# GpSimd splits the gate, up and down weights in pieces of 256 columns

## The chip, the cores and the metric

The kernel runs on one core of a Trainium2 chip. The metric is device time in microseconds for one execution. It is measured three times, and the median counts.

Five engines work side by side, each on its own queue and in the order of that queue: TensorE (PE, with its weight loads as PEld), VectorE (DVE), ScalarE (ACT), GpSimd (POOL) and SyncE (SP, which here only starts transfers). They wait for each other by semaphores.

## What is computed

Four batches of 1024 tokens, 128 features wide, in float32. Each batch goes through an attention block and then a mixture of experts, both between layer norms:

```python
x = x + layernorm(attention(layernorm(x)))
x = x + layernorm(ffn(layernorm(x)))

# attention: q, k, v = x @ W + b; causal scores; softmax over the whole
# (rows and columns) score matrix of a batch; weights @ v
m = max(scores over both axes); e = exp(scores - m); w = e / sum(e over both axes)

# ffn: 8 experts of 176 hidden features, the 2 best of a token weighted, plus a shared one of 352
hg = einsum('th,ehi->eti', xf, wg); hu = einsum('th,ehi->eti', xf, wu)
eo = einsum('eti,eih->eth', silu(hg) * hu, wd)
y  = einsum('te,eth->th', wdense, eo)
shared = silu(xf @ swg) * (xf @ swu) @ swd
return y + shared
```

The experts and the shared part together have 8 x 176 + 352 = 1760 hidden features. So the gate weights and the up weights are each one matrix of 128 x 1760, and the down weights are 14 chunks of up to 128 rows by 128 columns (13 full ones and one of 96 rows).

## The kernel before

**Precision.** TensorE multiplies in a format (`F32R`) that is shorter than float32. Where accuracy matters, an operand is split in an upper part `X_h` (a copy, rounded) and a lower part `X_l` (the operand minus the upper part). A product is then three matmuls: upper by upper, upper by lower, lower by upper (`split3`, lines 283 to 287). The weights are split once, at the start:

- gate: GpSimd copies `Wg_s` to `Wg_h` (128 x 1760, line 409), waits for that copy, and subtracts to get `Wg_l` (line 410);
- up: ScalarE makes `Wu_h` (line 1008), GpSimd subtracts to get `Wu_l` (line 415);
- down: VectorE first takes the mean of each row out of `Wd_s` (`centre_down`, lines 1077 to 1079; the tile is a view of `WS`), ScalarE makes `Wd_h` (lines 1012 and 1013), and GpSimd subtracts in two halves (`lower_down`, line 418): 7 chunks (896 columns), and later 6 chunks and the last one (768 columns, and 96 x 128).

In the trace `Wg_s` and `Wu_s` bear the name `work`, and `Wd_s` the name `WS`.

**Order.** Each engine's program is written out by hand. Batch 0's attention runs first and alone, with the loading and splitting of the weights beside it. After it, `body(b)` is run for b = 1 to 4: it interleaves the ffn of batch b-1 (28 steps of a gate, an up and a down projection) with the attention of batch b. The change touches only the first part, before `body(1)`.

**GpSimd's queue in the first part**, in order: constants; `pow_ln1` for batch 0; `key_products` twice (line 398, products of the normalised input with a vector, which VectorE sums and turns into `cs`); the copy and the subtraction of the gate weights; the subtraction of the up weights; `pow_attention(0, 0)` (lines 384 and 372, the reciprocal root for the layer norm of the attention's first half); the first half of the down weights; `pow_ln2(0, 0)` (lines 390, 372, 392); `pow_attention(0, 1)`; the second half of the down weights; `pow_ln2(0, 1)`; then `pow_ln1(1, ...)` and the key products of batch 1.

**VectorE's queue in the first part**: layer norm statistics of batch 0; `yT` (line 1112, lower parts of the transposed input); `key_terms` (line 1128 sums `OT` to `cs`, line 1129 adds and scales `cs`, a tile of 128 x 8); `keys` twice (line 1117, `KK_l`, lower part of the keys); 12 times `shift` (line 1134, the negative maximum of a score unit's rows), with `values` in between; `maximum`, `scale_values` (line 1156, `VP<-V,fac`), `epsilon` (lines 1162 and 1163), `centre_down`, `x1(0, 0)` (line 1170), `ln1_variance(1, 0)` (lines 1097 to 1107), `x1(0, 1)`, and so on.

**TensorE** in the first part: transposes, the key products in `SC`, then 12 score units (lines 553 to 557), of which the first waits for `KK_l`, then the attention's output and its transposes, with some matmuls whose result nobody reads (`fill`, line 759), and the first gate and up projections, which wait for `wgu_split` to be 2.

**ScalarE** in the first part: `KK_h` (line 867), the exponentials (line 882), `Wu_h`, evacuations and squares (line 819), `Wd_h`, and the normalised tiles (line 843).

Of the kernel before, what the change touches and what calls it, by code (L numbers as in the profile page):

```python
# [8 lines left out]
P = 128  # L9
# [7 lines left out]
FF = ROUTED + SHARED  # L17
# [20 lines left out]
F32 = mybir.dt.float32  # L38
F32R = mybir.dt.float32r
BF16 = mybir.dt.bfloat16  # L40
ALU = mybir.AluOpType
# [33 lines left out]
def sandwich(nc, x, Wq, bq, Wk, bk, Wv, bv, gate_w, wg, wu, wd, swg, swu, swd, out):  # L75
    ctx = ExitStack()
    with ctx:
        def sb(name, shape, dt=F32):
            return ctx.enter_context(nc.sbuf_tensor(name, shape, dt))

        def sem(name):
            return ctx.enter_context(nc.semaphore(name))
# [21 lines left out]
        Wd_s = WS[:, :, :].rearrange("p c t -> p (c t)")[:, 0:NC * P].rearrange("p (c h) -> p c h", h=P)  # L104
        Wg_h, Wg_l = sb("Wg_h", [P, FF], F32R), sb("Wg_l", [P, FF], F32R)
        Wu_h, Wu_l = sb("Wu_h", [P, FF], F32R), sb("Wu_l", [P, FF], F32R)
        Wd_h, Wd_l = sb("Wd_h", [P, NC, P], F32R), sb("Wd_l", [P, NC, P], F32R)
# [59 lines left out]
        Wg_s, Wu_s = work[:, 0:FF], work[:, FF:2 * FF]  # L167
# [41 lines left out]
        wgu_split = sem("wgu_split")  # L209
# [138 lines left out]
        def _(pool):  # L348
            n = [0]

            def step(ins):

                n[0] += 1
                ins.then_inc(pool_step, 1)
                pool.wait_ge(pool_step, n[0])
# [11 lines left out]
            for e in range(NE):  # L367
                last = nc.gpsimd.memset(ramp[:, e:e + 1], float(NE - e))
# [36 lines left out]
            key_products(0, 0)  # L405
            key_products(0, 1)

            def split(hi, lo, src):
                step(nc.gpsimd.tensor_copy(hi, src))
                return nc.gpsimd.tensor_tensor(lo, src, hi.bitcast(F32), ALU.subtract)  # L410

            pool.wait_ge(wg_loaded, 32)
            split(Wg_h[:, :], Wg_l[:, :], Wg_s[:, :]).then_inc(wgu_split, 1)
            pool.wait_ge(wu_upper, 1)
            nc.gpsimd.tensor_tensor(Wu_l[:, :], Wu_s[:, :], Wu_h[:, :].bitcast(F32), ALU.subtract
                                    ).then_inc(wgu_split, 1)
            def lower_down(c0, c1, r=P):
                return nc.gpsimd.tensor_tensor(Wd_l[0:r, c0:c1, :], Wd_s[0:r, c0:c1, :],
                                               Wd_h[0:r, c0:c1, :].bitcast(F32), ALU.subtract)

            pow_attention(0, 0)
            pool.wait_ge(wd_upper, 1)
            lower_down(0, NC // 2)
            pow_ln2(0, 0)
            pow_attention(0, 1)
            lower_down(NC // 2, NC - 1)
            lower_down(NC - 1, NC, LASTC).then_inc(wd_split, 1)
            pow_ln2(0, 1)
            pow_ln1(1, 0)
# [971 lines left out]
```

## Time and profile before

| | us |
|---|---|
| median of three runs | 420.12 |
| the three runs | 419.63, 420.12, 420.99 |
| the profiled execution, its own time | 420.33 |
| its span (first to last instruction) | 418.5 |

| engine | busy us | share of the span |
|---|---|---|
| TensorE matmuls | 373.3 | 89% |
| VectorE | 268.6 | 64% |
| ScalarE | 266.8 | 64% |
| GpSimd | 211.2 | 50% |

The profiled execution's time is its span and 1.8 us around it. All times of single rows below come from this one execution and count from the start of its span. A busy share is an average over the whole span; what a stretch is bound by is read from the chain of waits and from the timeline of that stretch. The chain of waits follows the work that ended last back from the end: each piece is released by the piece ahead of it.

### The profile page before, as it was taken

How to read it: one execution, taken by the hardware profiler on the slowest of the kernel's cores; microseconds unless marked ns; L12 is line 12 of the kernel's file. 1: busy time of each engine (PE TensorE's matmuls, PEld its weight loads, DVE VectorE, ACT ScalarE, POOL GpSimd, SP SyncE). 2: the span in 40 equal slices, each digit the busy share in tenths (PEclk: the TensorE clock that was granted, in tenths of full speed). 3: DMA queues.
4: the chain of work that ended last, by engine and by line, in shares of the span. 5: the costliest groups of instructions: out<-in, count | busy, mean ns of one | idle time of the engine just before them, and what ended most of it. 6: DMA issues, size and time to landing. Idle time of an engine off the chain costs nothing.

```text
span 418.5 us, 5531 instructions
## 1 busy us (share of the span) xinstructions
PE 373.3 (89%) x1658; PEld 281.7 (67%) x1658; DVE 268.6 (64%) x592; ACT 266.8 (64%) x669; POOL 211.2 (50%) x216
## 2 busy tenths in 40 slices
PE   3598888898899989998997799998899899999992
PEld 2385565675587868875675678775587777887881
DVE  4766746766468895956459595756465684674761
ACT  4454757565497966656596866666498756655552
POOL 3704742530296855610477656420296465576762
PEclk9999986899999999999999989999999999999998
DMA  7710000940140003630130001930130004762000
GB/s 224 210 50 3 0 0 3 248 130 27 33 118 2 0 25 99 183 102 25 53 98 2 26 27 37 239 104 26 37 116 0 25 27 124 182 206 72 6 22 25
DMA packets 27181, 30.72 MB, mean 73 GB/s; under 512 B 3048, under 2 KB 15824, under 8 KB 27152
## 3 DMA queue, kind: packets, MB, share of 16 engines
q1 hardware_dynamic: 26576, 30.24, 25.3%
q8 instruction: 13, 0.21, 0.2%
q10 hardware_dynamic: 576, 0.13, 0.1%
q14 instruction: 16, 0.13, 0.1%
HBM read 28.14 MB, written 2.23 MB: 73 GB/s over the span
## 4 chain that ended last, share of the span: by engine, by line
PE 66%; DVE 16%; ACT 10%; issue 5%; POOL 2%; POOLq 0%; DVEq 0%; ACTq 0%
PE SC L585 6%; PE GB L285 5%; PE GB L287 5%; PE GB L286 5%; PE UB L286 5%; PE UB L285 5%; PE UB L287 5%; PE DB L663 5%; PE DB L660 5%; PE DB L661 5%; PE SC L510 3%; ACT Y L843 2%; ACT E L882 2%; PE SC L553 2%; DVE work L1246 2%
## 5 line engine op out<-in xcount | busy, mean ns | idle before, releaser
L440 POOL TENSOR_TENSOR H_l<-work,H_h 128x512 fp32r<-128x512 f32 (+1 forms) x112 | 144.2, 1290 | 149.0 <-ACT H_h L912 118.0
L912 ACT ACTIVATE H_h<-work 128x512 fp32r<-128x512 f32 (+1 forms) x112 | 70.1, 626 | 15.6 <-DVE work L1259 14.4
L1246 DVE TENSOR_TENSOR work<-UB,WS 128x512 f32<-128x512 f32 x88 | 60.3, 686 | 22.8 <-PE UB L287 21.8
L918 ACT ACTIVATE GB<-GB 128x512 f32<-128x512 f32 x88 | 51.4, 587 | 34.1 <-PE GB L287 33.4
L1259 DVE TENSOR_TENSOR work<-work,GB 128x512 f32<-128x512 f32 x88 | 60.4, 686 | 12.4 <-ACT GB L918 6.5
L285 PE MATMUL GB<-Y_h,Wg_h 128*128 128x512 f32 (+1 forms) x112 | 48.5, 433 | 0.4 <-DVE Y_l L1177 0.4
L285 PE MATMUL UB<-Y_h,Wu_h 128*128 128x512 f32 (+1 forms) x112 | 46.0, 411 | 2.6 <-DVE work L1261 1.8
L660 PE MATMUL DB<-H_h,Wd_h 128*128 128x512 f32 (+1 forms) x112 | 45.8, 409 | 0.2
L287 PE MATMUL GB<-Y_h,Wg_l 128*128 128x512 f32 (+1 forms) x112 | 45.6, 407 | 0.0
L663 PE MATMUL DB<-H_l,Wd_h 128*128 128x512 f32 (+1 forms) x112 | 44.9, 401 | 0.4 <-POOL H_l L440 0.4
L286 PE MATMUL UB<-Y_l,Wu_h 128*128 128x512 f32 (+1 forms) x112 | 45.1, 403 | 0.0
L287 PE MATMUL UB<-Y_h,Wu_l 128*128 128x512 f32 (+1 forms) x112 | 45.1, 403 | 0.0
L661 PE MATMUL DB<-H_h,Wd_l 128*128 128x512 f32 (+1 forms) x112 | 45.0, 401 | 0.0
L286 PE MATMUL GB<-Y_l,Wg_h 128*128 128x512 f32 (+1 forms) x112 | 44.8, 400 | 0.0
L882 ACT ACTIVATE E<-SC,nbias 128x512 f32<-128x512 f32 (+3 forms) x40 | 23.5, 588 | 25.5 <-DVE nbias L1134 25.1
L585 PE MATMUL SC<-E,VP 128*128 128x512 f32 (+3 forms) x96 | 33.7, 493 | 3.6 <-DVE ez L1163 2.4
L1134 DVE TENSOR_REDUCE nbias<-SC 128x1 f32<-128x512 f32 (+3 forms) x40 | 22.6, 567 | 21.1 <-PE SC L557 12.6
L1261 DVE TENSOR_TENSOR work<-work,UB 128x512 f32<-128x512 f32 (+1 forms) x24 | 16.3, 684 | 29.2 <-ACT work L922 18.6
L585 PEld LDWEIGHTS SC<-E,VP 128*128 128x128 f32 x96 | 17.3, 190 | 17.6 <-issue 12.2
L285 PEld LDWEIGHTS UB<-Y_h,Wu_h 128*128 128x128 f32 (+1 forms) x112 | 21.4, 191 | 10.5 <-DVE work L1261 3.8
L660 PEld LDWEIGHTS DB<-H_h,Wd_h 128*128 128x128 f32 (+1 forms) x112 | 21.6, 193 | 5.9 <-ACT OF L926 1.0
L663 PEld LDWEIGHTS DB<-H_l,Wd_h 128*128 128x128 f32 (+1 forms) x112 | 21.4, 191 | 6.1 <-POOL H_l L440 0.8
(207 smaller groups left out, 707.5 us busy)
## 6 DMA issues: line engine op xcount, KB each, us to landing
WS<-wT_rows SPq DMA_DIRECT2D x32, 256.0 KB, 3.9
WS<-wT_rows SPq DMA_DIRECT2D x16, 224.0 KB, 4.3
WS<-wT_rows SPq DMA_DIRECT2D x16, 192.0 KB, 3.6
WS<-wT_rows SPq DMA_DIRECT2D x16, 160.0 KB, 4.0
WS<-wT_rows SPq DMA_DIRECT2D x16, 128.0 KB, 4.2
out<-X SPq DMA_DIRECT2D x8, 256.0 KB, 2.3
X<-in_L_attn_x SPq DMA_DIRECT2D x3, 512.0 KB, 3.8
WS<-wT_rows SPq DMA_DIRECT2D x16, 96.0 KB, 3.4
```

The lines of the kernel that those rows point to most:

```text
L285: nc.tensor.matmul(out_ap, wh, xh, start=True, stop=False)
L286: nc.tensor.matmul(out_ap, wh, xl, start=False, stop=False)
L287: return nc.tensor.matmul(out_ap, wl, xh, start=False, stop=True)
L440: nc.gpsimd.tensor_tensor(H_l[0:r, q, :], H[0:r, q, :], H_h[0:r, q, :].bitcast(F32), ALU.subtract).then_inc(lo_ready, 1)
L585: last = nc.tensor.matmul(SC[1 - h][:, c0:HALF], VP[:, u, :], E[:, UNIT_AT[u]:UNIT_AT[u] + HALF - c0], start=j == 0, stop=j == end - 1)
L660: nc.tensor.matmul(DB[:, :], Wd_h[0:r, w, :], H_h[0:r, q, :], start=c == 0, stop=False)
L661: nc.tensor.matmul(DB[:, :], Wd_l[0:r, w, :], H_h[0:r, q, :], start=False, stop=False)
L663: last = nc.tensor.matmul(DB[:, :], Wd_h[0:r, w, :], H_l[0:r, q, :], start=False, stop=c == NC - 1)
L912: nc.scalar.activation(H_h[0:r, k % RING, :], H[0:r, k % RING, :], ACT.Copy).then_inc(hi_ready, 1)
L918: nc.scalar.activation(GB[s % 3][:, :], GB[s % 3][:, :], ACT.Silu).then_inc(s_ready, 1)
L1246: v.tensor_tensor(TU[:, s % 2, :], UB[s % 2][:, :], WS[:, w, :], ALU.mult).then_inc(u_used, 1)
L1259: v.tensor_tensor(H[:, s % RING, :], TU[:, s % 2, :], GB[s % 3][:, :], ALU.mult).then_inc(h_ready, 1)
```

## The change

One helper (`parts`) cuts a width of columns in slices of 256. The copy of the gate weights becomes 7 instructions (6 of 256 columns and one of 224), and so do the subtractions of the gate and of the up weights. The subtraction of the down weights takes 2 chunks (256 columns) at a time: its first half is 4 instructions (256, 256, 256, 128), its second half 3 of 256 and, as before, one of 96 x 128. Nothing is waited for between the pieces of one matrix, and the semaphores are raised by the last piece, as before by the only one. The columns that are read and written, and the arithmetic, are the same.

```diff
-            def split(hi, lo, src):
-                step(nc.gpsimd.tensor_copy(hi, src))
-                return nc.gpsimd.tensor_tensor(lo, src, hi.bitcast(F32), ALU.subtract)
+            def parts(width):
+                return [slice(c, min(c + 2 * P, width)) for c in range(0, width, 2 * P)]
+
+            def lower_gate_up(lo, src, hi):
+                for c in parts(FF):
+                    last = nc.gpsimd.tensor_tensor(lo[:, c], src[:, c], hi[:, c].bitcast(F32), ALU.subtract)
+                return last
 
             pool.wait_ge(wg_loaded, 32)
-            split(Wg_h[:, :], Wg_l[:, :], Wg_s[:, :]).then_inc(wgu_split, 1)
+            for c in parts(FF):
+                last = nc.gpsimd.tensor_copy(Wg_h[:, c], Wg_s[:, c])
+            step(last)
+            lower_gate_up(Wg_l, Wg_s, Wg_h).then_inc(wgu_split, 1)
             pool.wait_ge(wu_upper, 1)
-            nc.gpsimd.tensor_tensor(Wu_l[:, :], Wu_s[:, :], Wu_h[:, :].bitcast(F32), ALU.subtract
-                                    ).then_inc(wgu_split, 1)
+            lower_gate_up(Wu_l, Wu_s, Wu_h).then_inc(wgu_split, 1)
+
             def lower_down(c0, c1, r=P):
-                return nc.gpsimd.tensor_tensor(Wd_l[0:r, c0:c1, :], Wd_s[0:r, c0:c1, :],
-                                               Wd_h[0:r, c0:c1, :].bitcast(F32), ALU.subtract)
+                for c in range(c0, c1, 2):
+                    w = slice(c, min(c + 2, c1))
+                    last = nc.gpsimd.tensor_tensor(Wd_l[0:r, w, :], Wd_s[0:r, w, :], Wd_h[0:r, w, :].bitcast(F32),
+                                                   ALU.subtract)
+                return last
```

The queue of GpSimd at the gate and up weights, between the key products and `pow_attention(0, 0)`, before (-) and now (+):

```order
 L398 TENSOR_TENSOR OT<-Y,wkbq_rep 128x512 x2
-L409 CAST Wg_h<-work 128x1760
-L410 TENSOR_TENSOR Wg_l<-work,Wg_h 128x1760
-L415 TENSOR_TENSOR Wu_l<-work,Wu_h 128x1760
+L418 CAST Wg_h<-work 128x256 x6
+L418 CAST Wg_h<-work 128x224
+L413 TENSOR_TENSOR Wg_l<-work,Wg_h 128x256 x6
+L413 TENSOR_TENSOR Wg_l<-work,Wg_h 128x224
+L413 TENSOR_TENSOR Wu_l<-work,Wu_h 128x256 x6
+L413 TENSOR_TENSOR Wu_l<-work,Wu_h 128x224
 L384 TENSOR_SCALAR ms_o<-ms_o,ez 128x4
```

Three instructions became 21, in the same place and order.

The queue of GpSimd at the first half of the down weights, between `pow_attention(0, 0)` and `pow_ln2(0, 0)`:

```order
 L372 TENSOR_TENSOR rs<-ms_o,neg_half 128x4
-L418 TENSOR_TENSOR Wd_l<-WS,Wd_h 128x896
+L427 TENSOR_TENSOR Wd_l<-WS,Wd_h 128x256 x3
+L427 TENSOR_TENSOR Wd_l<-WS,Wd_h 128x128
 L390 TENSOR_SCALAR ms_2<-ms_2 128x4
```

One instruction became four, and the scalings of `pow_ln2(0, 0)` still stand behind all of them. No other engine's queue differs in anything but line numbers.

## Rows read from the trace of the kernel before

**Rows 1.** The page: busy time and share of each engine; granted TensorE clock, 40 slices.
```profile
PE 373.3 (89%) x1658; PEld 281.7 (67%) x1658; DVE 268.6 (64%) x592; ACT 266.8 (64%) x669; POOL 211.2 (50%) x216
...
PEclk9999986899999999999999989999999999999998
```
**Rows 2.** Chain of waits in order of time: start, us, what.
```profile
15.41 3.73 DVE cs L1129
...
41.17 1.90 DVE WS L1079
...
45.78 2.11 POOL Wd_l L418
```
**Rows 3.** Timeline, 11 to 20 us: start, us, engine, instruction [idle before, releaser].
```profile
11.04 2.50 POOL L398 TENSOR_TENSOR OT<-Y,wkbq_rep 128x512 f32<-128x512 f32 x2 [1.49 <-DVE wkbq_rep L1344]
...
13.48 1.65 POOL L409 CAST Wg_h<-work 128x1760 fp32r<-128x1760 f32 x1
...
15.21 3.90 POOL L410 TENSOR_TENSOR Wg_l<-work,Wg_h 128x1760 fp32r<-128x1760 f32 x1
15.41 3.73 DVE L1129 TENSOR_SCALAR cs<-cs,bqbk 128x8 f32<-128x8 f32 x1
...
16.15 0.69 ACT L867 ACTIVATE KK_h<-SC,wqbk 128x512 fp32r<-128x512 f32 x1 [0.53 <-PE SC L287]
19.05 1.40 DVE L1117 SCALAR_TENSOR_TENSOR KK_l<-SC,wqbk,KK_h 128x512 fp32r<-128x512 f32 x2
...
19.93 0.77 PE L553 MATMUL SC<-YT_h,KK_h 128*128 128x512 f32 x1 [3.82 <-DVE KK_l L1117]
```
**Rows 4.** Lines 1129 and 418 by themselves: ns shortest/median/longest.
```profile
L1129 DVE TENSOR_SCALAR cs<-cs,bqbk x4: 230/590/3725, 15.4 to 267.9; 128x8 f32<-128x8 f32 x4
...
L418 POOL TENSOR_TENSOR Wd_l<-WS,Wd_h x3: 465/1837/2107, 45.8 to 52.7; 128x896 fp32r<-128x896 f32 x1, 128x768 fp32r<-128x768 f32 x1, 96x128 fp32r<-96x128 f32 x1
```
**Rows 5.** Timeline at 2 us: eight small GpSimd instructions back to back.
```profile
2.29 0.33 POOL L368 MEMSET ramp<- 128x1 f32 x8
```
**Rows 6.** Timeline, 36 to 43 us: the up weights and VectorE beside them.
```profile
36.01 1.21 DVE L1156 TENSOR_TENSOR VP<-V,fac 128x1024 f32<-128x1024 f32 x1
36.73 4.37 POOL L415 TENSOR_TENSOR Wu_l<-work,Wu_h 128x1760 fp32r<-128x1760 f32 x1 [17.62 <-ACT Wu_h L1008]
...
40.69 0.45 DVE L1078 TENSOR_SCALAR wmean<-wmean 128x13 f32<-128x13 f32 x1
...
41.17 1.89 DVE L1079 TENSOR_TENSOR WS<-WS,wmean 128x1664 f32<-128x1664 f32 x1
...
42.76 0.47 POOL L384 TENSOR_SCALAR ms_o<-ms_o,ez 128x4 f32<-128x4 f32 x1 [1.66 <-ACT OT L819]
```
**Rows 7.** Timeline, 46 to 48 us: VectorE and ScalarE beside the down weights.
```profile
46.33 1.57 DVE L1100 TENSOR_TENSOR dif_x<-st_x 128x4 f32<-128x4 f32 x1
...
47.53 0.19 ACT L819 ACTIVATION_READ_ACCUMULATOR Y<-X,nmu_r 128x1 f32 x1
...
47.83 0.15 DVE L1101 TENSOR_TENSOR sum_x<-st_x 128x4 f32<-128x4 f32 x1
47.85 0.23 POOL L390 TENSOR_SCALAR ms<-ms 128x4 f32<-128x4 f32 x1
```
**Rows 8.** Timeline of GpSimd behind the second half of the down weights.
```profile
53.82 0.25 POOL L390 TENSOR_SCALAR ms<-ms 128x4 f32<-128x4 f32 x1 [0.70 <-ACT Y L819]
```
**Rows 9.** Timeline of TensorE at two spacings; busy times and granted clock, 66 to 70.
```profile
20.49 0.63 PE L554 MATMUL SC<-YT_l,KK_h 128*128 128x512 f32 x1
20.92 0.63 PE L555 MATMUL SC<-YT_h,KK_l 128*128 128x512 f32 x1
...
25.99 0.40 PE L554 MATMUL UB<-YT_l,KK_h 128*128 128x512 f32 x1
26.23 0.39 PE L555 MATMUL UB<-YT_h,KK_l 128*128 128x512 f32 x1
...
66.00:70.00 4.00, 4.00 (x15) 2.70 (x14) 2.15 (x3) 2.40 (x6) 2.07 (x2) 0.50 0.00 0
```

## The prediction

> **What bounds the kernel now.** The page shows TensorE busy for 89% of the span and GpSimd for half of it [rows 1], so over the whole kernel GpSimd isn't the bound. But the change touches only the first 55 us, and there the average says nothing. So I read the chain of waits of that part next. Three pieces of it stand beside work that the change cuts up [rows 2]: VectorE's line 1129 at 15.41 for 3.73 us, VectorE's line 1079 at 41.17, and GpSimd's own down weights at 45.78 for 2.11 us.
>
> The timeline tells why the first is so long. Line 1129 works on a tile of 128 x 8. It starts at 15.41, 0.20 us after GpSimd has started its subtraction of the gate weights (15.21, for 3.90, so until 19.11), and it ends at 19.14 [rows 3]. Its shortest execution is 0.23 us [rows 4]. So it has not worked for 3.7 us, it has been held until GpSimd's one long instruction was over. The keys' lower parts behind it in VectorE's queue start at 19.05, and TensorE's first score matmul, idle for 3.82 us, at 19.93 [rows 3]. Everything later hangs on that.
>
> The same holding shows twice more. Line 1100 (128 x 4) runs from 46.33 to 47.90 and ends with GpSimd's down weights, 45.78 + 2.11 = 47.89 [rows 2, 7]. And it goes the other way: the up weights have as many columns as the gate weights, yet take 4.37 instead of 3.90; VectorE's `VP<-V,fac` was still running when they started at 36.73, and ended 0.49 us later, at 37.22 [rows 3, 6]. Not every VectorE instruction is held, only some that work on tiles in SBUF. What follows rests on one reading: whoever has started goes through, and the other waits for the end of an instruction.
>
> The Trainium skill says the same (SBUF — State Buffer, SBUF: two separate sides): VectorE and GpSimd share one pair of ports as an exclusive lock, held for the full instruction. These rows agree. It doesn't say whether the loser gets the ports between two queued instructions of the winner.
>
> **The change, step 1: what a piece costs.** Two subtractions of different width give a line: 3.90 us for 1760 columns [rows 3] and 2.107 for 896 [rows 4]. The difference is 1.79 us for 864 columns, 2.07 ns per column, and 0.25 us stay as a fixed part; a third, of 768 columns, should then take 1.84 and takes 1.837 [rows 4]. Back to back, two instructions of 512 columns take 2.50 us [rows 3] where the line would give 2 x 1.31 = 2.62, so about 0.1 of the fixed part overlaps. I take 0.17 us for each added two-input instruction, and 0.70 us from one piece of 256 to the next. That is 6 x 0.17 = 1.0 us for the gate weights, 1.0 for the up weights, 3 x 0.17 = 0.5 for the first and 2 x 0.17 = 0.35 for the second half of the down weights. The copy has one row (1.65 us, rows 3). Eight tiny instructions back to back take 0.33 us, 0.04 each [rows 5]; with 0.04 to 0.17 for each of its 6 added instructions it ends 0.25 to 1.0 us later than 15.13, at 15.4 to 16.1. It is one-input work, between these two ends, and I take 0.10: 15.7.
>
> **Step 2: the gain at line 1129.** It comes up at 15.41. If it now meets a piece of the copy, it waits up to 0.4 us and ends at about 15.8. If it isn't let in between pieces, it gets its turn where GpSimd itself waits for the last piece of the copy (at 15.7), and ends at about 16.0. If it meets a first piece of the subtraction, it waits up to 0.78 and ends at 16.4. I take 15.9 against 19.14. Is something else late then? The first keys need only what was ready before 16.15, the second ones need ScalarE's row at 16.15 and are ready at 16.84 [rows 3], behind the first and 1.5 us before the second score unit needs them. So scores start at about 16.8 instead of 19.93. **Gain 3.0**, with ends 2.6 and 3.4 (the latter if the keys start when ScalarE's first upper part is there). The added 1.0 us of the gate weights is covered: GpSimd is idle for 17.62 us behind them [rows 6], now about 13. If this step is wrong the gain is gone wholly.
>
> **Step 3: the loss at line 1079.** All of this part moves up by the 3.0; I keep the old clock and count what is added. The up weights now end at 37.22 + 7 x 0.70 = 42.1 instead of 41.10. Line 1078 came at 40.69 and was held to 41.14 [rows 6]; now it is let in after a piece, at 40.7 to 41.4. Line 1079 takes two inputs from SBUF and 1.89 us, so it competes too, and it comes when a piece has already started. It then starts at 41.5 if let in between pieces, or at 42.1 if not: 0.35 to 0.95 later than 41.17, on the chain. In the first case the last up piece waits for it until 43.4 and ends at 44.1, past the 42.76 at which `pow_attention(0, 0)` started, and the next vector work is late by about 1.1; part of this was slack, since ScalarE was busy with the down weights' upper part. I take **0.5** for both.
>
> **Step 4: the loss at the down weights.** GpSimd's first half stands on the chain. The squares which `pow_ln2(0, 0)` waits for are there at 47.72, only 0.13 us before GpSimd is free [rows 7], so the 0.5 us of three added instructions go to the end nearly in full. Line 1100 and its small followers now get in between the pieces, and hold GpSimd for 0.1 to 0.15 each [rows 7]: 2 or 3 times, 0.3. **Loss 0.8**, with ends 0.3 (nobody gets in, and overlap as in rows 5) and 1.2. The second half is covered: GpSimd waited 0.70 us for ScalarE behind it [rows 8], and 0.35 plus one or two intrusions just fit. Without this cover it would be another 0.3.
>
> **The sum.** 3.0 - 0.5 - 0.8 = 1.7 us. The profiled execution took 420.33, 0.21 more than the median; 420.33 - 1.7 = 418.6, and from the median 418.4. I say 418.5. With the ends of the terms the net is 3.4 - 0.35 - 0.3 = 2.75 to 2.6 - 0.95 - 1.2 - 0.3 (the second half uncovered) = 0.15.
>
> **TensorE's clock** adds to both sides. The first score matmuls start 0.43 us apart, and from 25.7 on 0.24 [rows 9]. The former is the spacing at 66 to 70 us, where the granted clock is 0.50, the 1.2 GHz level [rows 9]. TensorE had been idle for 3.82 us ahead of them; now it would be for about 0.7. If the fast level came a whole score unit of 1.3 us sooner after the start, 0.6 us more were gained. The slow stretches in the sixth to eighth slice [rows 1] can fall otherwise as well, at a cost or gain of the same size.
>
> **Rivals.**
>
> *The start gains and the added work eats it.* The pieces cost more than I take. With 0.35 us for each added instruction the down weights lose 1.05 and 0.5 for intrusions, the second half is no longer covered (0.3), and the up weights end at 43.2, which delays the vector work by another 0.8: net 3.0 - 2.65 = 0.35, 419.8. For it: pieces of two inputs and of this size have no row. Against it: the line of step 1 holds for three widths, and the smallest subtraction (96 x 128) takes 0.465 us where it gives 0.51 [rows 4].
>
> *More is gained.* Line 1079 finds the up weights done or gets in at once, few intrusions, and the fast clock comes sooner: 3.2 - 0.5 + 0.6 = 3.3, 416.8.
>
> *Slower: the waiting engine isn't let in between pieces.* Then the outcome hangs on one point, whether GpSimd's copy is over before VectorE comes at 15.41. At 0.04 us per added instruction [rows 5] it is over at 15.37, the subtraction starts first, and line 1129 is held for all seven pieces, to 15.45 + 4.9 = 20.35: 1.2 later than now. With 0.95 of step 3 and 0.5 of step 4 that makes 2.65, 422.8 from the median. Against it: line 1101 (two SBUF inputs, 128 x 4) and the held line 1100 both finish by 47.98 although GpSimd went on at 47.85 [rows 7]; so a held instruction is let in when GpSimd has its next one ready. That instruction had waited for nothing but the queue, as its squares were there at 47.72.
>
> The Trainium skill has a rule for this rival (GPSIMD Engine Reference, Instruction dispatch): each of GpSimd's cores starts the next instruction as soon as it finishes its share, without waiting for the others. By that rule the ports might never be free between pieces, and the time would be that of this rival. Rows 7 speak against it, with one case.
>
> *The change doesn't do what it says.* The queue shows 7, 7, 7, 4 and 4 instructions in the place of the long ones, so I give it nothing.
>
> **How the numbers follow.** The forecast (gain at the start, losses of 0.8 to 2.0) has 0.55, and about a fifth of that lies within 0.3% of before. More gained 0.15; eaten up 0.22; slower 0.08. A measurement of this kernel can tell 0.3%, 1.3 us, from no change. Faster is then 0.44 + 0.15 = 0.59, same 0.11 + 0.22 = 0.33, slower 0.08. The range leaves out the slower rival and the lower end of the larger gain: 416.3 to 420.4.
>
> **What would show it.** Right: line 1129 ends by 16.4, TensorE's first score unit starts at 16.7 to 17.2 and GpSimd's pieces stand 0.70 us apart, with `Wd_l` ending 0.5 to 0.8 later behind its start than the 2.11. VectorE's line 1079 starts 4.3 to 4.9 us after the up weights' first piece can run (now 41.17 - 37.22 = 3.95). Wrong: line 1129 lasting over 1 us, or pieces 0.9 us apart, or line 1100 still ending with the last piece of the down weights, which would mean that nobody is let in between.

## The result and the profile after

The changed kernel takes 415.89 us (median of four executions, 415.62 to 417.06), the kernel before 419.88 in the same comparison: 3.99 us less, a ratio of 0.9905 (95% interval 0.9879 to 0.9932). On another chip it was 416.14 against 420.09, 3.95 less (0.9883 to 0.9926). The interval lies wholly below 1, so the changed kernel is the faster one, by 1%. The forecast was 418.5, with a range from 416.3 to 420.4: right in its sign, but the measured time lies 0.4 us below the range, and the gain of 4.0 is about 2.5 times the 1.6 of the forecast.

The page of the changed kernel, for [rows 1]:

```profile
PE 371.1 (89%) x1658; PEld 280.1 (67%) x1658; DVE 265.7 (64%) x592; ACT 267.1 (64%) x669; POOL 215.3 (52%) x239
...
PEclk9999998899999999999999989999999899999998
```

GpSimd has 23 instructions and 4.1 us of work more, VectorE has 2.9 us less in the same 592 instructions: that is time in which it was not held. The clock digits show a shorter dip in the seventh and eighth slice.

The chain of waits, for [rows 2]:

```profile
15.45 0.23 DVE cs L1139
...
38.09 2.31 DVE WS L1089
...
43.12 2.54 POOL Wd_l L427 x4
```

Line 1139 is the old line 1129: 0.23 instead of 3.73 us. The other two are longer than before by 0.4 each. The timeline there (start, us, engine, instruction, in brackets the idle time ahead and who ended it), for [rows 3]:

```profile
13.11 2.45 POOL L418 CAST Wg_h<-work 128x256 fp32r<-128x256 f32 x7
...
15.45 0.23 DVE L1139 TENSOR_SCALAR cs<-cs,bqbk 128x8 f32<-128x8 f32 x1
15.61 0.75 DVE L1127 SCALAR_TENSOR_TENSOR KK_l<-SC,wqbk,KK_h 128x512 fp32r<-128x512 f32 x1
15.64 4.80 POOL L413 TENSOR_TENSOR Wg_l<-work,Wg_h 128x256 fp32r<-128x256 f32 x7
16.10 0.69 ACT L877 ACTIVATE KK_h<-SC,wqbk 128x512 fp32r<-128x512 f32 x1 [0.53 <-PE SC L287]
...
16.50 0.77 PE L563 MATMUL SC<-YT_h,KK_h 128*128 128x512 f32 x1 [0.44 <-DVE KK_l L1127]
```

The copy now ends at 15.56 and the subtraction starts at 15.64; VectorE's small instruction stands at their seam. The copy's six added instructions cost (2.45 - 1.65) / 6 = 0.13 us each, the subtraction's (4.80 - 3.90) / 6 = 0.15. The first score matmul starts 3.43 us earlier.

At the up weights, for [rows 6]:

```profile
32.76 1.21 DVE L1166 TENSOR_TENSOR VP<-V,fac 128x1024 f32<-128x1024 f32 x1
33.48 5.16 POOL L413 TENSOR_TENSOR Wu_l<-work,Wu_h 128x256 fp32r<-128x256 f32 x7 [13.04 <-ACT Wu_h L1018]
...
37.43 0.63 DVE L1088 TENSOR_SCALAR wmean<-wmean 128x13 f32<-128x13 f32 x1
38.09 2.30 DVE L1089 TENSOR_TENSOR WS<-WS,wmean 128x1664 f32<-128x1664 f32 x1
...
39.52 1.05 POOL L384 TENSOR_SCALAR ms_o<-ms_o,ez 128x4 f32<-128x4 f32 x1 [0.87 <-ACT OT L829]
```

The subtraction ends at 38.64, where it would have ended at 37.9 uncut (32.76 + 1.21 + 3.90). Line 1089 meets its last piece and takes 2.30 instead of 1.89. Then it holds GpSimd's line 384 in turn, 1.05 instead of 0.47. At the down weights, for [rows 7]:

```profile
43.86 0.70 DVE L1112 TENSOR_TENSOR vs_x<-st_x 128x4 f32<-128x4 f32 x1
44.60 0.66 DVE L1113 SCALAR_TENSOR_TENSOR dif_x<-dif_x 128x4 f32<-128x4 f32 x1
45.29 0.39 DVE L1114 TENSOR_SCALAR nmu<-sum_x 128x4 f32<-128x4 f32 x1
...
45.63 0.23 POOL L390 TENSOR_SCALAR ms<-ms 128x4 f32<-128x4 f32 x1
```

Instead of one long hold there are three short ones. They end at 44.56, 45.26 and 45.68, 0.70 and 0.42 apart, which is the pace of the pieces (256, 256 and 128 columns; the last one ends at 43.12 + 2.54 = 45.66). None of this VectorE work is on the chain of waits.

**Where the 3.2 us of the profiled pair went.** Four events cut each profile in stages: the first score matmul, the transpose of the row maxima, the first gate projection, and the values of batch 1 (the first matmuls with `Wv_s` behind 60 us). They stand at 19.93, 33.51, 55.56 and 72.42 before and at 16.50, 30.26, 53.35 and 69.11 after, of spans of 418.5 and 415.3. (The profiled execution of the changed kernel took 417.06 us, the slowest of its four; the other three took 415.62 to 415.92. That is why the pair differs by 3.2 here and by 4.0 in the medians.)

| | before | after | difference |
|---|---|---|---|
| up to the first score | 19.93 | 16.50 | -3.43 |
| scores | 13.58 | 13.76 | +0.18 |
| to the first gate projection | 22.05 | 23.09 | +1.04 |
| to batch 1's values | 16.86 | 15.76 | -1.10 |
| rest | 346.08 | 346.19 | +0.11 |

The first and third rows are the mechanisms of the forecast, 2.4 together. The fourth is no work that was changed, and it gives back all that the pieces cost in the third: the two together took 38.91 us before and 38.85 after. Busy times of the five engines and, behind them, the granted clock there, first of before, then of after:

```profile
58.00:62.00 4.00, 3.29 (x18) 3.14 (x19) 1.35 (x4) 1.32 (x4) 0.00 (x0) 0.74 0.00 0
62.00:66.00 4.00, 2.36 (x7) 1.46 (x6) 3.56 (x17) 3.99 (x8) 0.51 (x1) 0.50 0.00 0
```

```profile
58.00:62.00 4.00, 1.92 (x10) 1.30 (x9) 3.10 (x13) 3.00 (x6) 0.00 (x0) 1.00 0.00 0
62.00:66.00 4.00, 3.19 (x13) 2.14 (x14) 2.78 (x9) 3.66 (x9) 2.58 (x2) 0.71 0.00 0
```

0.50 is the lower level, 1.2 GHz. The kernel before went down to it at about 60 us, while batch 0's gate scores and second projections ran; the changed one only behind them. So the experiments had two questions: are the first and third rows what they seem, and is the rest the clock?

One thing about reading the clock. From 17 to 25 us the profile's granted clock is 1.00 in both kernels, although matmuls of 512 columns start 0.43 us apart for the first part of the scores. That is their spacing at 66 to 70 us of before, where the granted clock is 0.50 [rows 9]. For the score stage, "fast" and "slow" are therefore told by this spacing (0.23 to 0.24 or 0.43 us) and not by the granted clock.

### The profile page after: what moved, and what is told of

It reads as the page before. It is cut to its first block, busy times and chain, and to the rows that moved or that the text cites. A ratio compares the mean times of both kernels' runs of the same rounds, so it can differ in the third digit from the quotient of the medians.

```text
span 415.3 us, 5554 instructions
## 1 busy us (share of the span) xinstructions
PE 371.1 (89%) x1658; PEld 280.1 (67%) x1658; DVE 265.7 (64%) x592; ACT 267.1 (64%) x669; POOL 215.3 (52%) x239
## 4 chain that ended last, share of the span: by engine, by line
PE 66%; DVE 16%; ACT 9%; issue 6%; POOL 2%; POOLq 0%; DVEq 0%; ACTq 0%
PE SC L595 7%; PE GB L285 5%; PE GB L287 5%; PE GB L286 5%; PE UB L285 5%; PE UB L286 5%; PE UB L287 5%; PE DB L673 5%; PE DB L670 5%; PE DB L671 5%; PE SC L520 3%; ACT Y L853 3%; PE SC L563 2%; ACT E L892 2%; DVE work L1256 2%
```

## The experiments

All were run in four groups, each on a chip of its own together with the kernel before, whose time is given with each group. The ratios and their intervals (95%) are to that time. A difference between two other medians has no interval of its own; where an argument hangs on one, I give the uncertainty that follows from the two intervals to before.

### What part of the change does it (before: 420.09)

**after_again** is the changed kernel itself.

> The changed kernel itself, beside the kernels of this call on the same chip. Theory (the held VectorE instruction gives 3.4 us at 16.5 us of the span, the up and down weights take 1.2 back, TensorE's clock adds about 1 later): -3.2 to -4.2 us against before. Rival (the first comparison was lucky with the clock): -2.2.

Measured: 416.14, -3.95. The gain holds on another chip.

**gate_only**: lines 415 and 418 as before, only the gate weights in pieces. (`lower_down` is put back to one instruction as well, which the cut below leaves out.)

```diff
-            lower_gate_up(Wu_l, Wu_s, Wu_h).then_inc(wgu_split, 1)
+            nc.gpsimd.tensor_tensor(Wu_l[:, :], Wu_s[:, :], Wu_h[:, :].bitcast(F32), ALU.subtract
+                                    ).then_inc(wgu_split, 1)
...
```

> Only the gate weights in pieces; up and down weights in one instruction as before. Theory: the first score matmul at 16.5 as in the changed kernel, nothing taken back, so the first gate projection (before: 55.56, changed: 53.35) at 52.1 to 52.3, and the time 0.8 to 1.4 us below the changed kernel. Rival (pieces of the up and down weights help too, by letting VectorE in): as fast as the changed kernel or slower.

Measured: 415.69, ratio 0.9892 (0.9873 to 0.9911). The first gate projection came at 52.07, 0.8 ahead of after_again's 52.86, near the 52.1 to 52.3 that I expected; but the time was only 0.45 lower, not 0.8 to 1.4, and with medians as uncertain as these that is no difference. The stage behind it took 16.85 instead of 15.76 us: the granted clock was 0.50 from 58 to 66 us, where after_again had 1.00 and then 0.58, and in the profile the lead was lost.

**updown_only**: the other way round.

```diff
-            for c in parts(FF):
-                last = nc.gpsimd.tensor_copy(Wg_h[:, c], Wg_s[:, c])
-            step(last)
-            lower_gate_up(Wg_l, Wg_s, Wg_h).then_inc(wgu_split, 1)
+            step(nc.gpsimd.tensor_copy(Wg_h[:, :], Wg_s[:, :]))
+            nc.gpsimd.tensor_tensor(Wg_l[:, :], Wg_s[:, :], Wg_h[:, :].bitcast(F32), ALU.subtract).then_inc(wgu_split, 1)
```

> Only the up and down weights in pieces; gate weights as before. Theory: line 1129 held for 3.7 us as before, first gate projection 0.8 to 1.2 later than before (56.4 to 56.8), time +0.6 to +1.4 us. Rival (these pieces are part of the gain): faster than before.

Measured: 421.15, slower by 1.06 us (ratio 1.002, 1.0008 to 1.0031). The small instruction is held as before:

```profile
15.36 3.38 DVE L1137 TENSOR_SCALAR cs<-cs,bqbk 128x8 f32<-128x8 f32 x1
```

Its first gate projection came at 56.23, 0.67 later than before (0.8 to 1.2 expected). So the whole gain is in the gate weights, and the other pieces cost.

**gate_sub_only**: of the gate weights only the subtraction in pieces, and the up and down weights in one instruction each as in gate_only, so that GpSimd is inside a row of queued subtractions when the small instruction comes. (The cut shows only what differs from gate_only.)

```diff
-            for c in parts(FF):
-                last = nc.gpsimd.tensor_copy(Wg_h[:, c], Wg_s[:, c])
-            step(last)
+            step(nc.gpsimd.tensor_copy(Wg_h[:, :], Wg_s[:, :]))
```

> The copy of the gate weights in one instruction, ending at 15.1 before line 1129 comes; their subtraction in 7 pieces; up and down as before. This tells whether a held VectorE instruction is let in between two queued pieces. Theory (let in at the end of the first piece): line 1129 takes 0.5 to 0.7 us, first score matmul at 16.6 to 17.0, time 0 to 0.5 us above gate_only. Rival (only a real gap in GpSimd's work lets it in, as between copy and subtraction): line 1129 held for all seven pieces, 4.6 us, time 0.8 to 1.2 above before.

Measured: 417.00, ratio 0.9925 (0.9912 to 0.9939).

```profile
15.15 4.78 POOL L413 TENSOR_TENSOR Wg_l<-work,Wg_h 128x256 fp32r<-128x256 f32 x7
...
15.35 0.56 DVE L1135 TENSOR_SCALAR cs<-cs,bqbk 128x8 f32<-128x8 f32 x1
```

It ends at 15.91. A piece takes 0.73 us by itself, so the first one ended at 15.88. **VectorE is let in between two queued GpSimd instructions.** The slower rival of the forecast is ruled out. The time is 1.3 above gate_only, not the 0 to 0.5 that I expected, though the first score came only 0.05 later. In its profile the eight attention matmuls at 32.5 took 3.45 us where gate_only's took 2.38, at a granted clock of 0.63 from 32 to 36 us against 1.00. That profiled execution (416.59) was no slower than gate_only's (416.79), however, so where the 1.3 between the medians lies isn't shown.

### Does the sum need pieces, and does the clock hold the rest (before: 420.79)

**late_terms**: the kernel before, with one call moved in VectorE's queue.

```diff
             yT(0, 1)
-            key_terms(0)
             keys(0, 0)
             keys(0, 1)
             for u in range(NU):
                 shift(0, u)
+                if u == 3:
+                    key_terms(0)
```

> The kernel before, all weights in one instruction each, but line 1129 (with line 1128) stands behind the fourth score unit's maximum in VectorE's queue, where nothing hangs on it and GpSimd is nearly done. Theory (all of the gain is line 1129's holding up the keys behind it): first score matmul at 16.4 to 16.8, line 1129 not over 0.3 us, time as gate_only, -4 to -5 us against before. Rival (pieces bring something by themselves): at least 1 us slower than gate_only.

Measured: 415.74, -5.05 us (0.9861 to 0.9902).

```profile
15.55 0.75 DVE L1117 SCALAR_TENSOR_TENSOR KK_l<-SC,wqbk,KK_h 128x512 fp32r<-128x512 f32 x1 [1.32 <-ACT KK_h L867]
...
21.05 0.23 DVE L1129 TENSOR_SCALAR cs<-cs,bqbk 128x8 f32<-128x8 f32 x1
```

In VectorE's timeline the keys are released by ScalarE now, and the moved instruction takes 0.23 us. The first score starts at 16.45 without any piece. What the change won at the start was that one instruction of 0.23 us, standing ahead of the keys, was no longer held.

The 5.05 can't be told from the changed kernel's 3.95 by these medians: the two were taken on different chips, and their intervals overlap.

**before_fill, after_fill, gate_only_fill**: the three kernels with matmuls whose result nobody reads, in two places where TensorE waits.

```diff
+            def warm(n):
+                for _ in range(n):
+                    nc.tensor.matmul(DB[:, :], A_h[:, :], Y2_h[:, 0:HALF], start=True, stop=True)
...
             y2T(0, 1)
+            warm(3)
             gate(0, alone=True)
             projections(0, 1)
+            warm(8)
             yT(1, 0)
```

> The kernel before, with matmuls that nobody reads in two places where TensorE waits (3 ahead of batch 0's gate scores, 8 ahead of batch 1's first transposes), so that its clock has less reason to fall between 58 and 77 us. Theory (the part of the gain beyond 2.2 to 2.7 us is the clock of that stretch): granted clock at 58 to 70 above the 0.74 and 0.50 of before, and 1 to 2 us saved against before. Rival (the slow stretch costs nothing, other engines are the bound there): same time or up to 1 us slower.

> The same matmuls in the changed kernel, where that stretch was slow for a shorter time. Theory: 0.3 to 1.3 us below the changed kernel, and the difference to before_fill 2.2 to 3.2 us, smaller than the 4.0 between the two kernels without them. Rival (the later gain has nothing to do with the clock): the difference to before_fill stays 4.

> Only the gate weights in pieces, and the extra matmuls. Theory: the 0.8 us by which gate_only was ahead at the first gate projection and which it lost again to a slower clock are kept, so 0.5 to 1.5 below gate_only and after_fill, 414.5. Rival: as after_fill.

Measured: 419.55, 415.88 and 414.80 (ratios 0.9966, 0.9887 and 0.9862, the first 0.9953 to 0.998). The granted clock stayed at 1.00 from 58 to 80 us in all three, and the stage from the first gate projection to batch 1's values took 15.13, 15.11 and 15.14 us: the dip costs 1.7 us in the kernel before and 0.65 in the changed one. But the difference of the first two is still 3.67, not 2.2 to 3.2. This stage alone doesn't explain the rest. (The profiles give back 1.73 and 0.65 us there; the medians fell by 1.24 and, from 3.95 to 4.91 below before, by 0.96.) Their profiles show a second place: after_fill's score stage took 11.24 us, before_fill's 13.38.

```profile
16.43 0.76 PE L563 MATMUL SC<-YT_h,KK_h 128*128 128x512 f32 x1 [0.44 <-DVE KK_l L1133]
17.00 0.48 PE L564 MATMUL SC<-YT_l,KK_h 128*128 128x512 f32 x1
17.32 0.40 PE L565 MATMUL SC<-YT_h,KK_l 128*128 128x512 f32 x1
```

Here TensorE turned fast during the second matmul, which starts 0.6 us after the first score. In the kernel before, the first matmul shorter than at the slow spacing starts 5.80 us after it. Counted so, the seven profiles so far whose scores start at 16.4 to 16.7 (none with matmuls added ahead of them) have 5.8 (after), 4.9 (after_again), 4.9 (gate_only), 4.4 (gate_sub_only), 0.6 (after_fill), 1.0 (late_terms) and 5.8 us (gate_only_fill); the three that start at 19.5 to 20.0 have 5.8 (before), 4.4 (updown_only) and 5.4 (before_fill).

### The same pair with the clock up in the score stage (before: 420.77 and 420.49)

**before_warm, after_warm, gate_only_warm, late_terms_warm**: to the former, small matmuls are added at the start, some between the first transposes and keys, 12 (in the kernel before) or 4 (in the others) ahead of the scores, and 5 behind them. In these kernels `warm` multiplies by `YT_h` where it stands behind the scores; the cut leaves that out.

```diff
+            def small(n):
+                for _ in range(n):
+                    nc.tensor.matmul(UB[1][:, 0:P], identb[:, :], maskb[:, :], start=True, stop=True)
...
+            small(44)
             pe.wait_ge(small_loaded, 16 * 4)
...
+            small(6)
             yT(0, 0, alone=True)
+            small(6)
             yT(0, 1, alone=True)
             pe.wait_ge(prep_dve, 1)
+            small(8)
             keys(0, 0)
             keys(0, 1)
+            fill(12)
...
+            pe.wait_ge(v_ev, 2)
+            warm(5)
             max_row(0)
```

> The kernel before with matmuls that nobody reads wherever TensorE waits in the first 65 us: small ones while the inputs load and between the first transposes, 12 ahead of the scores, 5 behind them, 3 and 8 later as in before_fill. Its clock should then be fast from before the first score on. Theory (the two kernels differ by 2.4 us of held instructions and added pieces, the rest is when the clock rises and falls): score stage (first score matmul to the maximum's transpose) 11.2 us instead of 13.0 to 13.6, time 1.5 to 2.5 below before_fill, and after_warm only 2.0 to 2.8 below this one. Rival (the changed kernel's larger gain has another cause): the difference to after_warm stays 3.5 to 4.

> The changed kernel with the same extra matmuls (4 instead of 12 ahead of the scores, as TensorE waits for less there). Theory: score stage 11.2 us as in before_warm, so 2.0 to 2.8 us below before_warm, and only 0.5 to 1.5 below after_fill, whose score stage was fast in some executions already. Rival: 3.5 to 4 below before_warm.

> Only the gate weights in pieces, with the same extra matmuls as after_warm. Theory: with the clock out of the way the pieces of the up and down weights show their price, so 0.8 to 1.2 us below after_warm. Rival (they cost nothing in the end): same as after_warm.

> All weights in one instruction each, lines 1128 and 1129 behind the fourth score unit's maximum, with the same extra matmuls. Theory: as gate_only_warm within 0.5 us. Rival (moving the sum costs VectorE time where it is the bound, once the scores run at the fast clock): 0.5 to 1.4 above gate_only_warm.

Measured: 417.69, 415.85, 414.40 and 413.74. The score stage took 10.88, 10.89, 10.89 and 10.90 us. So before and after differ by 1.84, less than expected, and after_warm was no further below before than after_fill, where 0.5 to 1.5 was expected: in the two profiles the 44 small matmuls had taken 4.06 and 4.85 us, which put the changed kernel's first keys at 15.30 against 14.34. I repeated the pair without that delay: 24 small ones, none ahead of the first transposes, then 4 and 6.

> As before_warm, with 24 instead of 44 small matmuls while the inputs load, none ahead of the first transposes and 4 and 6 instead of 6 and 8 behind them, so that no transposes are delayed. Theory: first score matmul at 19.5 to 20.0 (20.72 in before_warm), score stage 10.9 us if the clock is fast by then, time 416.5 to 417.5.

> The same in the changed kernel. Theory: first score matmul at 16.2 to 16.7, and the time 2.0 to 2.8 us below before_warm2. Rival (the changed kernel gains more than held instruction and pieces, and not by the clock): 3.5 to 4 below.

> No pieces, lines 1128 and 1129 behind the fourth score unit's maximum, with the same extra matmuls as after_warm2. Theory: 0.8 to 1.4 us below after_warm2 (the price of the pieces of the up and down weights), 413 or less, the fastest version. Rival (the pieces help elsewhere): as after_warm2 or above.

Measured: 417.53, 415.19 and 414.42 (ratios 0.9923, 0.9894 to 0.9952; 0.9874, 0.9859 to 0.9889; 0.9852, 0.9828 to 0.9876). **Before and after now differ by 2.34**, within the expected 2.0 to 2.8. But the two intervals leave 1.4 us to either side of this, so by the medians alone the rival's 3.5 isn't excluded, and the first pair's 1.84, with 1.1 to either side, suffers from the late start. The stages of the profiles decide more. The two maxima's transposes, before_warm2 first:

```profile
31.35 0.27 PE L570 MATMUL SC<-ident,mx 128*1 128x128 f32 x1 [0.21 <-ACT E L899]
```

```profile
28.14 0.27 PE L580 MATMUL SC<-ident,mx 128*1 128x128 f32 x1 [0.21 <-ACT E L909]
```

They are 3.21 apart, and so are the first scores (20.47 and 17.26): with the clock up, the score stage is 10.88 us in both, and the stage from the first gate projection to batch 1's values 15.13 and 15.12. Then the pieces of the up and down weights take their part back:

```profile
53.39 0.47 PE L285 MATMUL GB<-Y_h,Wg_h 128*128 128x512 f32 x1 [0.41 <-DVE Y_l L1194]
```

```profile
51.45 0.47 PE L285 MATMUL GB<-Y_h,Wg_h 128*128 128x512 f32 x1 [0.40 <-DVE Y_l L1204]
```

1.94 apart. The first scores of both came later than I expected (20.47, not 19.5 to 20.0, and 17.26, not 16.2 to 16.7), the changed kernel's by 0.2 more against its own start without these matmuls (16.50, against 19.93), so that much of the shrunken gain is the extra matmuls' own. gate_only_warm is 1.45 below after_warm (0.8 to 1.2 expected), late_terms_warm2 0.77 below after_warm2 (0.8 to 1.4 expected, and the fastest time). Both have the sign of a price of the pieces, but between medians as uncertain as these neither gives its size; the stages give 1.0 to 1.3. late_terms_warm is 0.66 below gate_only_warm, just more than the 0.5 I allowed, and that is no clear difference either.

**The stages of all profiles**, in us:

| kernel | first score | scores | to first projection | to batch 1's values | rest |
|---|---|---|---|---|---|
| before | 19.93 | 13.58 | 22.05 | 16.86 | 346.1 |
| updown_only | 19.54 | 13.03 | 23.66 | 15.50 | 347.8 |
| before_fill | 20.02 | 13.38 | 22.07 | 15.13 | 347.2 |
| before_warm2 | 20.47 | 10.88 | 22.04 | 15.13 | 347.0 |
| before_warm | 20.72 | 10.88 | 22.04 | 15.13 | 348.0 |
| after | 16.50 | 13.76 | 23.09 | 15.76 | 346.2 |
| after_again | 16.44 | 13.31 | 23.11 | 15.76 | 346.1 |
| after_fill | 16.43 | 11.24 | 23.10 | 15.11 | 347.2 |
| after_warm | 18.42 | 10.89 | 23.11 | 15.19 | 348.2 |
| after_warm2 | 17.26 | 10.88 | 23.31 | 15.12 | 347.4 |
| gate_only | 16.66 | 13.35 | 22.06 | 16.85 | 346.1 |
| gate_sub_only | 16.71 | 12.99 | 23.21 | 15.70 | 346.2 |
| gate_only_fill | 16.44 | 13.70 | 22.05 | 15.14 | 345.3 |
| gate_only_warm | 18.50 | 10.89 | 22.05 | 15.14 | 346.1 |
| late_terms | 16.45 | 11.47 | 22.01 | 16.80 | 347.2 |
| late_terms_warm | 17.84 | 10.90 | 22.02 | 15.13 | 346.3 |
| late_terms_warm2 | 17.79 | 10.90 | 22.05 | 15.13 | 347.9 |

The score stage is the same work everywhere, and ranges over 2.9 us; so does the rest. The third stage tells the kernels with cut up and down weights (23.1 and more) from those without (22.0), but for gate_sub_only, where slow attention matmuls are in it (updown_only's has them too: granted clock 0.57 from 34 to 38 us).

The third and fourth stages together say what became of the pieces' cost. With the clock kept up they take 37.2 us without cut up and down weights and 38.2 to 38.4 with them: the pieces cost 1.0 to 1.3. Without the extra matmuls they take 38.8 to 38.9 in six of seven profiles, cut or uncut (before 38.91, after 38.85, gate_only 38.91), and 39.2 in updown_only: who comes to the first gate projection a microsecond earlier loses it again in the slow stretch behind it.

**late_terms_warm** has the lowest median, 413.74 against 420.77 (ratio 0.9835, 0.982 to 0.9851), without any piece.

## Why the prediction was right and wrong

**What bounds the part, and step 2.** Right. Line 1129 was held by one long GpSimd instruction, its hold went, and the first score came 3.43 us earlier; 3.0 was forecast, with 3.4 as the upper end. The term was 0.4 too small. I let the small instruction wait for a piece and end at 15.9; it ended at 15.68 and wasn't held at all (in the eight profiles with a cut copy it took 0.23 to 0.45 us). The rest is rounding (19.93 - 16.8 is 3.1) and 0.1 us behind it. late_terms, with 3.48 us and no piece, shows that nothing else was in it.

**Step 1, the price of a piece.** 0.13 to 0.15 us for each added instruction, where I took 0.10 for the copy and 0.17 for the subtractions; the pieces of 256 took 0.73 us, not 0.70.

**Step 3.** Right in mechanism and size: VectorE's row operation was held for 0.41 us by the last piece. By its end (40.39, 2.67 ahead of before's 43.06), against the 3.25 by which the maxima were ahead, 0.58 was lost; 0.5 was forecast. **Step 4.** 0.43 us were lost for three added instructions (2.54 against 2.11), and I had forecast 0.8: the small VectorE instructions that get in between pieces cost GpSimd nothing that shows. All in all the pieces cost 1.04 instead of 1.3 by the first gate projection. The cover of the second half held: GpSimd still waited 0.41 us behind it.

**TensorE's clock: the step that failed.** The forecast set the clock beside the sum, as 0.6 us to either side, and put nothing for it in the sum. With the clock kept up by extra matmuls the two kernels differ by 2.34 us; without them by 4.0. The difference, some 1.6 us of the gain, is an estimate of the clock's part, and by the intervals it can be anything from nothing to 3 us. Firmer are two places in the profiles. At 58 to 77 us the slow stretch costs the kernel before 1.7 us and the changed one 0.65, so 1.1 of the gain was there. It cancelled what steps 3 and 4 had lost: the forecast's loss of 1.3 had come true as 1.04, and at batch 1's values, 3.31 us earlier, nothing of it was left. In the score stage the slow matmuls cost 2.7 us in the kernel before and 2.9 in the changed one (13.58 and 13.76 against 10.88), so there the profiled pair gained nothing. But kernels whose TensorE waits for 0.4 to 0.7 us ahead of the scores instead of 3.6 to 3.8 came through with 0.4 to 0.6 in two of seven profiles, while those with the longer wait never did in three. Numbers so small don't show that the shorter wait is the reason. How these shares mix in an unprofiled execution isn't shown either; the executions of one kernel spread by 1.2 to 4.8 us.

The sum's other part was too small by 0.4 + 0.3 = 0.7; 1.7 + 0.7 is the 2.4 of the first and third stages. The range ended at 416.3 because its lower end was built from the terms of held instructions with 0.6 of clock, and not from the cost of the slow stretches. That could have been read from before: its first five score units took 5.8 us, with 0.43 us instead of 0.24 between matmuls of 512 columns [rows 9], and by these two spacings over 2 us of that would be gone (an estimate; 2.7 were gone in before_warm2). That it could be lost or won was readable; which execution would win it was not.

**The rivals.** "More is gained" (0.15, 416.8) was nearest. "Eaten up" fell by the price of a piece. "Slower" fell by gate_sub_only: its one row of evidence against it was right. Its own case didn't fit together either: a copy that ends at 15.37 lets the subtraction start 0.08 us later as before, at 15.45, and line 1129 comes at 15.41. Of the signs named for "right", line 1129 ended in time (15.68), the first score was earlier (16.50 against 16.7 to 17.2), and `Wd_l` took 0.43 more against 0.5 to 0.8.

**Open**: why the last 346 us take from 345.3 to 348.2 us in kernels that have the same work there. The granted clock digits differ between them there too, but no experiment touched that stretch.

## What to carry to other kernels

A VectorE instruction of a fifth of a microsecond can take 3.7 if it meets a long GpSimd instruction that reads and writes SBUF. Look for small VectorE rows whose longest time is many times their shortest and ends with a GpSimd row; first move them to where nothing hangs on them, which costs nothing (-5.05 us here; the cut's -3.95 can't be told from it), and cut the GpSimd instruction only where that can't be done, as each cut costs 0.15 us. And when a change moves the waits of TensorE, price the slow matmuls of both kernels as a term of the sum: they can add to a gain, and they can swallow one whole, as gate_only's microsecond in its profile.

## What was new about the hardware

- VectorE was let in at the end of a GpSimd instruction even when the next was queued with no wait: its line took 0.56 us beside seven subtractions of 0.73 in gate_sub_only, and three in a row ended with a piece at the down weights (0.70, 0.66, 0.39). GpSimd itself is slowed by such a small visitor by nothing that the rows show: four pieces take 2.54 us with three visits, and the four of the second half 2.55 with one.
- TensorE's turn to the fast spacing came 0.6 to 5.8 us after the first score in the same instructions, in six profiles with the same wait of 0.44 us ahead of them.
- A slow stretch can swallow a lead. The stages from the maxima to batch 1's values took 38.9 us in sum whether they lost 1.0 us to pieces or not; with the clock kept up, 37.2 and 38.2.
- 11 matmuls that nobody reads, placed where TensorE waits, shorten the kernel before by 1.24 us (ratio 0.9966).
